# Row statistics of four tiles made by ScalarE instead of VectorE, and one weight half sum made later

## The diff under test

Tiles 12 to 15 leave VectorE's list. ScalarE makes their sums in units 4, 7, 8 and 10: a copy that sums the row, the negated mean, and a square that sums. GpSimd's scales of these tiles start from those sums, and are made in units 8 (tiles 12, 13) and 11 (14, 15); tiles 10 and 11 have their own in unit 5. One half sum of w1 leaves unit 10, so that four come after the router's exponential instead of three, and what stood in the counting rounds 0 to 7 beside them stands in rounds 1 to 8.

```diff
-STATS = {0: (2, 3), 1: (4, 5), 2: (6, 7), 3: (8, 9), 4: (10, 11), 5: (12, 13), 8: (14,), 9: (15,)}
-EDGE1 = (0, 2, 4, 6, 10, 14, 16)
-SCALES1 = {0: 1, 1: 2, 3: 3, 5: 4, 9: 5}
+STATS = {0: (2, 3), 1: (4, 5), 2: (6, 7), 3: (8, 9), 4: (10, 11)}
+STATS_A = {4: 12, 7: 13, 8: 14, 10: 15}
+FROM_A = min(STATS_A.values())
+EDGE1 = (0, 2, 4, 6, 10, FROM_A, 14, 16)
+SCALES1 = {0: 1, 1: 2, 3: 3, 5: 4, 8: 5, 11: 6}
...
-SUMS = (10, 11, 14, 15)
+SUMS = (11, 14, 15)
...
             for r in range(ROUNDS):
...
-                if r == 0:
+                if r == 1:
                     top_everywhere(1, 0, PW)
...
+            def sums_of_rows(t):
+
+                i = t - FROM_A
+                one = slice(i, i + 1)
+                act.wait_ge(s_x[piece_of(t)], 16)
+                if i > 0:
+                    act.wait_ge(s_sq1, i)
+                nc.scalar.activation(square1[:, :], x_sb[:, t, :], ACT.Copy, accum_out=sum1[:, one]).then_inc(s_sum1, 1)
+                act.wait_ge(s_sum1, i + 1)
+                nc.scalar.activation(neg1[:, one], sum1[:, one], ACT.Copy, scale=-1.0 / D).then_inc(s_neg1, 1)
+                act.wait_ge(s_neg1, i + 1)
+                nc.scalar.activation(square1[:, :], x_sb[:, t, :], ACT.Square, bias=neg1[:, one],
+                                     accum_out=sq1[:, one]).then_inc(s_sq1, 1)
...
                         take_rows(t)
                         sum_squares(t)
+                if u in STATS_A:
+                    sums_of_rows(STATS_A[u])
                 if u in SUMS:
                     w1_half_row(SUMS.index(u))
...
             def scales1(g):
...
+                by_act = EDGE1[g] >= FROM_A
+                there = slice(EDGE1[g] - FROM_A, EDGE1[g + 1] - FROM_A)
+                if by_act:
+                    pool.wait_ge(s_sq1, EDGE1[g + 1] - FROM_A)
+                    hold(pool, "pool")
+                    nc.gpsimd.tensor_scalar(var1[:, some], sq1[:, there], 1.0 / D, EPS, ALU.mult, ALU.add).then_inc(s_var1, 1)
+                else:
...
             def between(r):
 
-                if r == 0:
+                if r == 1:
                     dve.wait_ge(c_w1sum, START + 2 * CT)
...
-                elif r == 4:
+                elif r == 5:
                     scales_of(1, 0)
...
-                elif r == 7:
+                elif r == 8:
                     step(nc.vector.tensor_scalar(vals[:, :, :, 3], rest[:, :, :], 2048.0, None, ALU.mult))
```

More of the change, by code:

```diff
@@ L221, in program @@
         nb1 = sb("nb1", [P, TT])
+        square1 = sb("square1", [P, D], BF16)
+        sum1 = sb("sum1", [P, TT - FROM_A])
+        neg1 = sb("neg1", [P, TT - FROM_A])
+        sq1 = sb("sq1", [P, TT - FROM_A])
         sum2 = sb("sum2", [P, TT])
@@ L302, in program @@
         s_mv1 = sem("moments1_ready")
+        s_sum1 = sem("sums1_ready")
+        s_neg1 = sem("means1_negated")
+        s_sq1 = sem("squares1_summed")
         s_var1 = sem("var1_done")
@@ L887, in scales1 @@
                 some = slice(EDGE1[g], EDGE1[g + 1])
-                pool.wait_ge(s_mv1, EDGE1[g + 1])
-                hold(pool, "pool")
-                nc.gpsimd.tensor_scalar(var1[:, some], mv1[:, some, 1], EPS, None, ALU.add).then_inc(s_var1, 1)
+                by_act = EDGE1[g] >= FROM_A
[5 more added lines that the diff above has]
+                else:
+                    pool.wait_ge(s_mv1, EDGE1[g + 1])
+                    hold(pool, "pool")
+                    nc.gpsimd.tensor_scalar(var1[:, some], mv1[:, some, 1], EPS, None, ALU.add).then_inc(s_var1, 1)
                 pool.wait_ge(s_var1, g)
@@ L893, in scales1 @@
                 pool.wait_ge(s_r1, g)
-                nc.gpsimd.tensor_tensor(nb1[:, some], mv1[:, some, 0], r1[:, some], ALU.mult).then_inc(s_nb, 1)
+                mean = neg1[:, there] if by_act else mv1[:, some, 0]
+                nc.gpsimd.tensor_tensor(nb1[:, some], mean, r1[:, some], ALU.mult).then_inc(s_nb, 1)
                 pool.wait_ge(s_nb, 2 * g - 1)
-                nc.gpsimd.tensor_scalar(nb1[:, some], nb1[:, some], -1.0, -SHIFT, ALU.mult, ALU.add).then_inc(s_nb, 1)
+                nc.gpsimd.tensor_scalar(nb1[:, some], nb1[:, some], 1.0 if by_act else -1.0, -SHIFT,
+                                        ALU.mult, ALU.add).then_inc(s_nb, 1)
             def m_rows(t):
@@ L1242, in between @@
             def between(r):
-                if r == 0:
+                if r == 1:
                     dve.wait_ge(c_w1sum, START + 2 * CT)
                     nc.vector.tensor_reduce(wtop[:, 0:1], wmax[:, 0, :], AX.X, ALU.max).then_inc(c_wtop, 1)
-                elif r == 1:
+                elif r == 2:
                     widest(1, 0, PW)
-                elif r == 2:
+                elif r == 3:
                     power_of(1, 0)
-                elif r == 3:
+                elif r == 4:
                     bounded_power(1, 0)
-                elif r == 4:
+                elif r == 5:
                     scales_of(1, 0)
-                elif r == 5:
+                elif r == 6:
                     step(nc.vector.tensor_copy(vals[:, :, :, 2], rest[:, :, :]))
-                elif r == 6:
+                elif r == 7:
                     step(nc.vector.tensor_tensor(rest[:, :, :], rest[:, :, :], vals[:, :, :, 2], ALU.subtract))
-                elif r == 7:
+                elif r == 8:
                     step(nc.vector.tensor_scalar(vals[:, :, :, 3], rest[:, :, :], 2048.0, None, ALU.mult))
```

## What the kernel has to compute

```python
def reference(x, ctx, g_xattn, g_ffn, time_decay, time_first, Wg, bg, W1, W2):
    # 8 x 256 rows of 512, float32
    x = x + tanh(g_xattn[0]) * wkv(time_decay, time_first, k=layernorm(x), v=ctx)
    x = x + tanh(g_ffn[0]) * moe(layernorm(x))
    return x

def layernorm(x):                       # over the 512 of a row
    m = mean(x); v = var(x)
    return (x - m) / sqrt(v + 1e-5)

def wkv(...):                           # per channel, a recurrence over the 256 rows of a sequence
    y_t = (e1 * aa + e2 * v_t) / (e1 * bb + e2)

def moe(x):                             # 4 experts, top 2 of the router's logits,
    ...                                 # each expert takes its 512 best rows:
    y = gelu(rows @ W1[i]) @ W2[i] * p  # W1 512 x 2048, W2 2048 x 512
```

## Baseline

| | before |
|---|---|
| time, median of 3 | 495.68 us (495.61 to 496.16) |
| the profiled execution | 495.46 us, span 493.7 us |
| busy in the span | PE 418.9, DVE 316.3, ACT 252.8, POOL 115.1 us |
| busy from 40 to 60 us | PE 15.21, DVE 19.79, ACT 12.43, POOL 15.32 of 20 us |
| busy from 60 to 80 us | PE 15.38, DVE 19.72, ACT 17.23, POOL 9.58 of 20 us |
| bn_stats of one tile (L1030), bn_aggr (L1035) | 670 ns, 166 ns |
| row copy with sum on ACT (L747), readout of a sum, negated mean (L752) | 581, 192, 203 ns |
| ACT idle before the Ln of a unit (L763), 20 units | 20.5 us, 20.4 of it released by DVE's `den` |
| a half sum of w1 (L779) and its readout | 1044 and 189 ns |

### Profiler output for the unedited kernel

How to read it: one execution, slowest core, us unless ns; L and a number is a source line. 1 busy time by engine, 2 the same in 40 slices (tenths; PEclk the granted TensorE clock), 3 DMA queues, 4 the chain that set the end, 5 groups by cost and what they waited for, 6 DMA issues and landing times.

```text
span 493.7 us, 7252 instructions
## 1 busy us (share of the span) xinstructions
PE 418.9 (85%) x2009; PEld 200.7 (41%) x2009; DVE 316.3 (64%) x608; ACT 252.8 (51%) x382; POOL 115.1 (23%) x128
## 2 busy tenths in 40 slices
PE   3578877710189999999999999999999999999992
PEld 2344433300044444444444444444444444444440
DVE  7989999788759993291788338278823727771000
ACT  6547688876425447671455676154469524440000
POOL 0857736751031003132000312100031210001111
PEclk9978899965589999999999999999999999999997
DMA  7893011399034406629100754800083220000311
GB/s 267 315 391 121 17 71 41 144 301 397 32 85 151 189 0 242 207 38 343 24 1 0 282 164 105 282 16 0 1 324 122 34 31 1 0 0 1 42 23 21
DMA packets 23123, 59.57 MB, mean 121 GB/s; under 512 B 1280, under 2 KB 1408, under 8 KB 21056
## 3 DMA queue, kind: packets, MB, share of 16 engines
q1 hardware_dynamic: 19008, 50.15, 27.3%
q0 software_dynamic: 3664, 8.65, 8.6%
q10 hardware_dynamic: 432, 0.54, 0.3%
HBM read 46.76 MB, written 12.58 MB: 120 GB/s over the span
## 4 chain that ended last, share of the span: by engine, by line
PE 70%; DVE 18%; issue 4%; ACT 4%; POOL 1%; DMA 1%; ACTq 0%; DVEq 0%; POOLq 0%
PE ps L656 34%; PE ps L671 34%; DVE arena L1045 6%; DVE arena L1064 2%; DVE bn L1030 2%; DVE arena L1278 2%; DVE arena L1075 1%; PE ps L619 1%; DMA arena<-xn_table,idx 1%; ACT rows L747 1%; ACT arena L763 1%; DVE arena L1060 1%; ACT arena L766 1%; POOL arena L976 0%; DVE arena L1333 0%
## 5 line engine op out<-in xcount | busy, mean ns | idle before, releaser
L656 PE MATMUL ps<-arena,early 128*128 128x512 f16 x768 | 166.4, 379 | 1.3 <-ACT arena L839 1.3
L671 PE MATMUL ps<-arena 128*128 128x512 f16 x768 | 167.4, 379 | 0.0
L656 PEld LDWEIGHTS ps<-arena,early 128*128 x768 | 75.0, 98 | 92.0 <-issue 2.2
L671 PEld LDWEIGHTS ps<-arena 128*128 128x128 f16 x768 | 74.9, 98 | 88.6
L854 ACT ACTIVATE arena<-ps,up 128x512 f32<-128x512 f32 x64 | 44.0, 687 | 84.0 <-PE ps L656 80.0
L1404 DVE TENSOR_SCALAR arena<-ps,yscale 128x512 f32<-128x512 f32 x16 | 12.0, 750 | 82.7 <-PE ps L671 61.3
L985 POOL DMA_INDIRECT result<-arena,idx x16 | 28.1, 1755 | 158.0 <-DVE arena L1404 143.7
L849 ACT ACTIVATE arena<-rows,down x64 | 45.6, 712 | 30.1 <-PE ps L671 30.1
L1389 DVE SCALAR_TENSOR_TENSOR arena<-arena,h_down 128x512 f32 x64 | 48.1, 751 | 9.6 <-DVE arena L1387 0.8
L1364 DVE SCALAR_TENSOR_TENSOR early<-w_raw,down,early 128x2048 f16<-128x2048 f32 x16 | 36.9, 2346 | 25.8 <-ACT early L812 22.3
L976 POOL DMA_INDIRECT arena<-xn_table,idx x16 | 16.7, 1047 | 140.7 <-DVE plist L1347 137.0
(11 more groups left out here) (168 smaller groups left out, 382.0 us busy)
## 6 DMA issues: line engine op xcount, KB each, us to landing
w_raw<-in_L_ffn_W SPq DMA_DIRECT2D x4, 4096.0 KB, 14.3
rows<-in_L_ffn_W SPq DMA_DIRECT2D x3, 4096.0 KB, 16.3
rows<-in_L_ffn_W SPq DMA_DIRECT2D x4, 1024.0 KB, 11.2
result<-rows SPq DMA_DIRECT2D x3, 1024.0 KB, 6.9
early<-in_ctx SPq DMA_DIRECT2D x2, 1024.0 KB, 6.3
rows<-in_x SPq DMA_DIRECT2D x2, 1024.0 KB, 11.1
xn_table<-arena SPq DMA_DIRECT2D x4, 512.0 KB, 3.6
xn_table<-arena SPq DMA_DIRECT2D x2, 1024.0 KB, 7.6
```

Source lines behind the costliest of these rows:

```text
L656: last = nc.tensor.matmul(ps[:, PH[q], :], w[:, k, at], t[:, k, :], start=n == 0, stop=n == 3 * CT - 1)
L671: last = nc.tensor.matmul(ps[:, PY[s % 2], :], h[:, t, s * P:(s + 1) * P], w[:, t, :], start=t == 0 and n == 0, stop=t == HT - 1 and n == 2)
```

## A guess before measuring

VectorE was taken to set the stage's pace from 27 to 82 us; units 5, 8 and 9 would save 1.07 + 0.46 + 0.46, about 2.0 us, with ScalarE's added work hidden, giving 493.8 us, range 492.9 to 495.4.

## Timing with the edit

Change in run time: -0.42%.

The kernel after takes 493.69 us (median of 6 runs, 493.35 to 494.0) against 495.71 us of the kernel before (6 runs, 495.61 to 496.16): a ratio of 0.9958, 95% interval 0.9948 to 0.9969, 2.0 us faster. The two profiled executions are 495.46 and 493.85 us, so they stand 1.6 us apart: the one before lies 0.25 us under its median, the one after 0.16 us over its own.

What follows compares the result with a forecast made beforehand.

Steps and rivals of the forecast that it cites:

- the chain of waits: First stage, 27 to 82 us: the chain stays on VectorE, busy 19.79 of the 20 us from 40 to 60.
- Pricing by whole units: VectorE, units 5, 8, 9: from 5.56, 4.96 and 4.96 us to 4.50 each, about 2.0 us saved.
- the reason that the prediction gave: VectorE: statistics are worth less than their busy time, as a unit without them waits for the scan before patching starts.
- 1.8 us a tile: ScalarE: a tile's 0.72 us square, copy, negated mean and two readouts cost some 1.8 us.
- late by about half a microsecond in unit 10: ScalarE, unit 10: statistics cost 1.9 against 1.23 us removed; the lag misses VectorE, and units 12 and 13 recover it.
- About 3 us: ScalarE, units 4, 7 and 8: idle time of about 3 us before the next unit's Ln.
- the 0.75 us before that unit's own Ln: ScalarE, unit 10: idle time before that unit's Ln, read as the unit being tight.
- The rival that ScalarE does not catch up and ends the stage late (497.7 us): Stage tail: ScalarE's 6 us net added work partly lands there, 2 us beyond VectorE's gain; slower by over 0.2%: 0.05.
- The half sum: Behind the stage: the fourth costs ScalarE 1.2 us in idle time; no effect on the kernel expected.
- relief for ScalarE in unit 10: Unit 10: the half sum that leaves frees 1.23 us of ScalarE against statistics costing 1.9 us.
- The first w1 scaling: Behind the stage: may start about a microsecond late, with ScalarE idle long before the first tokens.
- the row copies that end the stage: Stage end, on ScalarE: row copies and squares start 2 us earlier and are otherwise the same.

## Looking back

### Why the prediction was right, and the steps that missed

**The cause, and its size.** The kernel got 2.0 us faster (495.71 to 493.69 us) because VectorE, which sets the pace of the first stage, no longer makes the statistics of four tiles. The prediction had said about 2.0 us and 493.8 us. Units of the stage without statistics took 4.50 us before, unit 5 with two tiles 5.56 and units 8 and 9 with one tile 4.96 each; after the change all three take 4.49 to 4.50 us. With the same statistics made once more on VectorE for nobody, and everything else as after, units 5, 8 and 9 took 5.55, 4.96 and 4.95 us and the kernel 496.0 us, beside 496.0 us for the kernel before on that chip. That is the whole gain undone by those instructions alone. The prediction read the chain of waits as staying on VectorE. In unit 9 before, it runs over TensorE from 50.54 to 55.36 us; but unit 9 took the same 4.96 us as unit 8, so the price stood.

**Pricing by whole units.** The prediction took the difference between units with and without statistics, not the busy time of the instructions. By busy time four tiles of 0.670 + 0.166 us are 3.3 us; 1.99 us were got. In unit 8 one tile moved what follows by 0.46 us where its busy time is 0.84. Of the 0.38 us between, 0.13 is the time that VectorE without statistics waits for the scan, the reason that the prediction gave; 0.08 is the start of the copy before the record of `bn_stats` ends, and 0.17 is `bn_aggr`, which lay in a gap (0.22 us from the copy to `den` with it, 0.20 us without). So the stated reason was a third of it, and the rule of whole units took in the rest unseen.

**ScalarE's work is hidden.** Foreseen: 1.8 us a tile, hidden in idle time, late by about half a microsecond in unit 10 and caught up in units 12 and 13. Measured: 1.69 us a tile, 0.15 us late at the Ln of units 9 and 11, and waiting for VectorE again at unit 12.

The prediction read that idle time too generously. About 3 us were counted in each of units 4, 7 and 8, but what VectorE gains there is lost to ScalarE's idle time: before the Ln of unit 5 it went from 3.19 to 0.45 us (1.69 for the tile, 1.05 because that Ln comes earlier), and before the Ln of unit 9 from 2.87 us to none, as ScalarE also waits 0.81 us in unit 8 for GpSimd's scales. For unit 10 the prediction took the 0.75 us before that unit's own Ln, while the statistics stand behind it and spend the 0.41 us before the Ln of unit 11.

The rival that ScalarE does not catch up and ends the stage late (497.7 us) did not happen even with the half sum back in unit 10: ScalarE was then 1.06 us later at unit 11, had the same 0.41 us to spare at unit 15 as before, and the kernel took 494.01 us. Without any statistics of these tiles it took 493.89 us.

The Trainium skill, in Perfetto Trace Analysis, section Optimizing Scalar/DVE Operations, says that with a saturated VectorE it may make sense to give some of its work to ScalarE; here the runs agree: VectorE was busy 19.79 of the 20 us from 40 to 60 us before and ScalarE 12.43, and the kernel got 2.0 us faster.

**The half sum.** The prediction expected nothing from it behind the stage, and counted its 1.23 us as relief for ScalarE in unit 10 (measured: 1.05 us more idle time before the Ln of unit 11). Moved alone in the kernel before, it gave 495.78 us against 496.0 us, ratio 0.9998 with an interval of 0.9989 to 1.0007: nothing. It was not needed as relief either, by the 494.01 us above. The first w1 scaling was foreseen about a microsecond late; it starts at 116.71 us instead of 117.71, after a wait of 0.66 us for a factor that VectorE makes in a counting round, so 0.7 us late against a chain that is 1.7 us earlier there, and ScalarE then idles 14.42 us where it idled 15.06.

**The tail of the stage.** The prediction said that the row copies that end the stage start 2 us earlier and are otherwise the same. In the profiled execution they started 1.97 us earlier, and 0.3 us of that was lost within them: ScalarE's copy of the router's first half waited for TensorE, which ran at a granted clock of 0.50 from 83 to 86 us, so the counting started 1.69 us earlier and the profiled execution is 493.85 us, 1.6 us under that of before. The median of six runs shows 2.0 us, with an interval of 1.5 to 2.6 us that can't tell whether the other executions lose the 0.3 us too. So that the median agrees with the forecast to 0.1 us is in part luck.

### What to carry to other kernels

On the engine that sets the pace, price an instruction by comparing two otherwise equal rounds of the loop with and without it; its busy time says too much where it fills a wait or overlaps its neighbours (0.46 us against 0.84 us here). Before moving work to a helper engine, sum its idle time round by round, take off what the engine that sets the pace will gain in that round (3.19 us became 0.45 us here by a tile of 1.69), and ask where a delay is given back: here ScalarE could be 1.2 us late in one round and 0.7 us in the next at no cost, because its result was needed a round later. A second edit that makes room on the helper is worth trying alone and undoing alone; this one was not needed.

### What the runs showed of the hardware

TensorE falls to half its clock for some 2 to 9 us at places that move from one kernel's execution to the next, though its own program in the stage is the same. From 30 to 98 us its granted clock was 0.50 in the kernel before from 31 to 40 and from 51 to 54 us, in the kernel after from 32 to 34 and from 83 to 86 us, in the one with VectorE's statistics added from 48 to 54 and from 85 to 88 us, and with the half sum moved alone from 32 to 35, from 53 to 55 and from 80 to 82 us. Ahead of the last stretch of these three kernels it had been idle for a while: 0.00 us busy from 80 to 81 us in the kernel after, 0.00 from 82 to 83 and 0.36 from 78 to 79 in the two others; but the kernel before has the same pause, 0.00 us busy from 82 to 83 us, and kept its clock at 1.00 behind it. The clock is 0.50 there and 1.00 around it, the levels 1.2 and 2.4 GHz. It differs between executions of one kernel too: the mean granted clock of the six runs of the kernel after went from 0.946 to 0.954. The Trainium skill, in TensorE: Matmul & The Clock Gate, section What's actually happening, describes a clock with these two levels that activity releases, and says that the same kernel shows other numbers of slow products from run to run; the traces agree as far as the two levels go, and the six runs with the second point.

What such a stretch costs depends on where it falls. In unit 9 of the kernel before it cost nothing, since that unit took the same 4.96 us as unit 8; in unit 8 of the kernel that makes no statistics of the four tiles the scans kept their 4.50 us; with the half sum moved alone, the one from 80 to 82 us left the time from unit 16 to the counting at 22.8 us. At the end of unit 15, where ScalarE then waits 0.19 to 0.21 us for TensorE, the three kernels that had it took 23.1 us there, 0.3 us longer. A difference of 0.3 us between two profiles of this kernel is therefore by itself no evidence on an edit.
